# Graph attention over a 4096-node adjacency matrix: part of the int32-to-bit converts moves from VectorE to ScalarE

## What was changed

From the second pair on, two of the eight converts of every block run on ScalarE: units 3 and 7 of even blocks, units 1 and 5 of odd ones. ScalarE writes Sign(0.5 - x) as int8, so that an edge has all bits set and a non-edge has 0x01; `join` masks those with the block's bit in the same instruction. In ScalarE's order a convert of unit g stands after the signs of unit g + 2 of the block before, and that of unit 7 at the block's end. A second semaphore counts ScalarE's converts. ScalarE's last pair is taken out of its loop in the first layer.

```diff
+CONVERT_LATE = 2
...
+        def by_act(pair, u, g):
+            first = isinstance(pair, int) and pair == 0
+            return not first and g % 4 == (1 if u else 3)
...
 (SyncE, load)
-                        sp.wait_ge(stage_read, G - STAGES + 1)
+                        if g >= STAGES:
+                            wait_converted(sp, pair, u, g - STAGES)
+                        else:
+                            wait_converted(sp, *before(pair, u), g - STAGES + NG)
...
 (ScalarE)
+                def convert(pair, u, g):
+
+                    act.wait_ge(adj_in[g % STAGES], (2 * pair + u) * 32 + 16 * (g // STAGES + 1))
+                    if u:
+                        if g >= 2:
+                            act.wait_ge(edges_ready, pair * NG + (g - 1))
+                        to = oddbits[:, g % 2, :]
+                    else:
+                        to = edges(pair, g)
+                    act.activation(to.bitcast(I8), stage(g % STAGES), ACT.Sign, bias=half_one[:, :], scale=-1.0).then_inc(stage_read_act, 1)
...
+                        at = g - CONVERT_LATE
+                        if layer == 0 and not is_last(pair, u) and at >= 0 and by_act(pair + u, 1 - u, at):
+                            convert(pair + u, 1 - u, at)
+                        if first and not u:
                             continue
...
+                    if layer == 0 and not is_last(pair, u):
+                        for late in range(NG - CONVERT_LATE, NG):
+                            if by_act(pair + u, 1 - u, late):
+                                convert(pair + u, 1 - u, late)
...
-                blocks(act, signs_of)
+                blocks(act, signs_of, peel_last=layer == 0)
...
 (VectorE)
-                        dve.wait_ge(stage_read, unit(0, pair, 1, g) + 1)
+                        wait_converted(dve, pair, 1, g)
                         dve.wait_ge(pos_ready, unit(0, pair, 0, g) + 1)
-                        dve.tensor_tensor(edges(pair, g), edges(pair, g), oddbits[:, g % 2, :], ALU.bitwise_or).then_inc(edges_ready, 1)
+                        even, odd = edges(pair, g), oddbits[:, g % 2, :]
+                        if by_act(pair, 1, g):
+                            last = dve.scalar_tensor_tensor(out=even, in0=odd, scalar=BIT[1] * 0x01010101, in1=even,
+                                                            op0=ALU.bitwise_and, op1=ALU.bitwise_or)
+                        elif by_act(pair, 0, g):
+                            last = dve.scalar_tensor_tensor(out=even, in0=even, scalar=BIT[0] * 0x01010101, in1=odd,
+                                                            op0=ALU.bitwise_and, op1=ALU.bitwise_or)
+                        else:
+                            last = dve.tensor_tensor(even, even, odd, ALU.bitwise_or)
+                        last.then_inc(edges_ready, 1)
...
-                        if layer == 0 and not (final and u):
+                        if layer == 0 and not (final and u) and not by_act(pair + u, 1 - u, g):
                             convert(pair + u, 1 - u, g)
```

More of the change, by code:

```diff
@@ L122, in build @@
         minus_half = sb("minus_half", [P, T], F32)
+        half_one = sb("half_one", [P, 1], F32)
         offset = sb("offset", [P, BT], F32)
@@ L154, in build @@
         stage_read = sem("stage_read")
+        stage_read_act = sem("stage_read_act")
         edges_ready = sem("edges_ready")
@@ L313, in unit, with converted_by, wait_converted @@
             return (2 * pair + u) * NG + g + layer * NB * NG
+        def by_act(pair, u, g):
+            first = isinstance(pair, int) and pair == 0
+            return not first and g % 4 == (1 if u else 3)
+        def converted_by(pair, u, g, act):
+            per = NG // 4
+            done = sum(1 for k in range(g + 1) if k % 4 == (1 if u else 3))
+            acts = u * per + done
+            return pair * (2 * per) + (acts - 2 * per) if act else pair * (2 * (NG - per)) + (2 * per + u * NG + g + 1 - acts)
+        def wait_converted(eng, pair, u, g):
+            if isinstance(pair, int) and pair == 0:
+                eng.wait_ge(stage_read, u * NG + g + 1)
+            elif by_act(pair, u, g):
+                eng.wait_ge(stage_read_act, converted_by(pair, u, g, True))
+            else:
+                eng.wait_ge(stage_read, converted_by(pair, u, g, False))
         block = ctx.enter_context(nc.Block())
@@ L353, in _ @@
             pe.wait_ge(params_in, 16 * 9)
-            pe.wait_ge(cleared, 4)
+            pe.wait_ge(cleared, 5)
             for l in range(2):
@@ L474, in _ @@
             pool.memset(minus_half[:, :], -0.5).then_inc(cleared, 1)
+            pool.memset(half_one[:, :], 0.5).then_inc(cleared, 1)
             pool.memset(offset[:, :], MIX - 1.0).then_inc(offset_ready, 1)
             pool.wait_ge(offset_ready, 1)
-            pool.wait_ge(cleared, 3)
+            pool.wait_ge(cleared, 4)
             pool.affine_select(out=ident[:, :], in_=ident[:, :], compare_op=ALU.not_equal, fill=1.0,
@@ L685, in _ @@
                 act.wait_ge(vc_ready, layer + 1)
+                act.wait_ge(const_ready, 1)
                 group_signs(0, 0, 0)
@@ L787, in _ @@
             dve.wait_ge(params_in, 16 * 9)
-            dve.wait_ge(cleared, 3)
+            dve.wait_ge(cleared, 4)
             for l in range(2):
@@ L950, in bits @@
                     if layer == 0 and not u and not first:
-                        dve.wait_ge(stage_read, unit(0, pair, u, NG - 1) + 1)
+                        wait_converted(dve, pair, u, NG - 2)
+                        wait_converted(dve, pair, u, NG - 1)
                     if own and not (first and not u):
@@ L989, in bits @@
                         if layer == 0 and first and not u:
-                            dve.wait_ge(stage_read, g + 1)
+                            wait_converted(dve, pair, u, g)
                         if own:
@@ L996, in bits @@
                         if layer == 0 and is_last(pair, u) and g >= SLOTS[0]:
-                            dve.wait_ge(stage_read, NB * NG)
+                            wait_converted(dve, pair, u, NG - 3)
+                            wait_converted(dve, pair, u, NG - 1)
                         elif not (first and not u and g < SLOTS[layer]):
```

## What the kernel has to compute

```python
def _gat_layer(h, adj_mask, W_l, lw, lb, a):
    Wh = h @ W_l
    u = Wh @ L1 @ a
    v = Wh @ L2 @ a
    e = leaky_relu(u + v.T + c, negative_slope=ALPHA)
    scores = where(adj_mask, e, NEG_INF)
    att = softmax(scores, axis=1)
    return elu(att @ Wh)          # layers 2 and 3
# layer 1: the same attention, slope 0.01, bias instead of elu
h = maximum(layernorm(x), 0.0)
x = x + layer1(h, adj)
h = maximum(layernorm(x), 0.0)
x = x + concat([h, h1, h2]) @ mlp_w + mlp_b    # h1, h2: two more layers
```

## Where the time went without the edit

| what | value |
|---|---|
| median of 3 runs | 761.9 us (761.9 to 763.19) |
| profiled execution, its own time | 760.37 us |
| profiled execution, span | 758.4 us |
| busy over the span: TensorE, VectorE, ScalarE, GpSimd | 82%, 81%, 60%, 26% |
| chain of waits: TensorE, VectorE, issue | 46%, 22%, 10% |
| adjacency loads (q1): bytes, share of 16 DMA engines | 69.46 MB, 29.6% of the span |

### Its profile

The page is one execution under the profiler, slowest core; times in us unless marked ns, Lnnn a source line. Parts: engine busy times, 40 slices in busy tenths (PEclk is TensorE's granted clock), DMA queues, the critical chain, the costliest instruction groups (busy, mean ns, idle before and its releaser), DMA issues.

```text
span 758.4 us, 17597 instructions
## 1 busy us (share of the span) xinstructions
PE 621.5 (82%) x6579; PEld 589.2 (78%) x6579; DVE 613.5 (81%) x1096; ACT 455.9 (60%) x807; POOL 199.1 (26%) x204
## 2 busy tenths in 40 slices
PE   3926789788788778376999999989369999999985
PEld 2825678677688677266999999978269999999975
DVE  5779999999999994599977778874799779777782
ACT  2345695876668571267665876761458866767630
POOL 2946323413514424366000000001371000000000
PEclk9998999999999999689999999999699999999998
DMA  7998789899989500010000000100000000000000
GB/s 280 204 273 250 264 309 255 314 252 339 313 193 400 157 15 1 1 29 1 2 16 5 13 14 14 16 15 1 4 26 3 8 2 9 7 7 8 8 2 14
DMA packets 27320, 76.58 MB, mean 101 GB/s; under 512 B 15008, under 2 KB 16256, under 8 KB 18944
## 3 DMA queue, kind: packets, MB, share of 16 engines
q1 hardware_dynamic: 12096, 69.46, 29.6%
q10 hardware_dynamic: 15168, 6.34, 3.8%
HBM read 74.70 MB, written 1.10 MB: 100 GB/s over the span
## 4 chain that ended last, share of the span: by engine, by line
PE 46%; DVE 22%; issue 10%; POOL 3%; DMA 3%; DVEq 1%; ACT 1%; POOLq 0%; SPq 0%; ACTq 0%
PE ps L425 42%; DVE signs L831 3%; DVE room L980 3%; DVE room L1000 3%; DMA room<-adj_dram 3%; PE ps L392 3%; DVE oddbits L762 2%; DVE S L883 2%; DVE yf L968 2%; PE ps L379 1%; DVE S L888 1%; POOL S L557 1%; POOL num L566 1%; POOL X L563 1%; DVE num L891 1%
## 5 line engine op out<-in xcount | busy, mean ns | idle before, releaser
L425 PE MATMUL ps<-Y,room 128*128 128x195 bf16 x6144 | 554.5, 250 | 92.4 <-DVE room L980 53.6
L425 PEld LDWEIGHTS ps<-Y,room 128*128 128x128 fp8e4 x6144 | 529.4, 98 | 111.6 <-issue 89.9
L678 ACT ACTIVATE signs<-U,vc 128x512 int8 (+1 forms) x616 | 386.4, 709 | 70.3 <-DMA u_rows_dram<-vu 42.4
L1000 DVE SCALAR_TENSOR_TENSOR room<-mask,signs 128x512 uint32<-128x512 uint32 x192 | 134.5, 701 | 23.0 <-ACT signs L678 14.6
L980 DVE SCALAR_TENSOR_TENSOR room<-mask,room 128x512 uint32<-128x512 uint32 x192 | 142.5, 742 | 0.8
L883 DVE TENSOR_REDUCE S<-ps 128x260 f32<-128x780 f32 (+1 forms) x54 | 44.9, 872 | 69.1 <-PE ps L425 69.1
L831 DVE TENSOR_SCALAR signs<-U,nvc 128x512 uint8 (+1 forms) x152 | 88.3, 589 | 0.0
L495 POOL TENSOR_TENSOR whsum<-whsum,Wh 128x260 f32<-128x260 f32 (+1 forms) x26 | 21.4, 822 | 179.9 <-ACT Wh L631 179.1
L590 POOL TENSOR_TENSOR X<-X,yf 128x256 f32 (+2 forms) x27 | 19.1, 707 | 176.1 <-ACT yf L638 175.0
L615 ACT ACTIVATE hT<-ps 64x512 f32<-64x512 f32 (+1 forms) x27 | 14.7, 544 | 82.1 <-PE ps L379 82.1
L522 POOL TENSOR_TENSOR yf<-Wh,bd 128x260 f32<-128x260 f32 x48 | 44.2, 943 | 11.1 <-ACT bd L688 9.7
(11 more groups left out here) (88 smaller groups left out, 334.2 us busy)
## 6 DMA issues: line engine op xcount, KB each, us to landing
room<-adj_dram SPq DMA_DIRECT2D x64, 1024.0 KB, 8.8
U<-u_rows_dram ACTq DMA_DIRECT2D x17, 256.0 KB, 4.6
U<-u_rows_dram ACTq DMA_DIRECT2D x1, 1792.0 KB, 9.6
X<-x_dram SPq DMA_DIRECT2D x4, 256.0 KB, 3.7
out_dram<-X SPq DMA_DIRECT2D x7, 128.0 KB, 1.9
u_rows_dram<-vu ACTq DMA_DIRECT2D x17, 2.0 KB, 11.2
out_dram<-X SPq DMA_DIRECT2D x2, 64.0 KB, 1.6
rhs<-w_dram SPq DMA_DIRECT2D x1, 48.0 KB, 3.9
```

Of the source, the lines that this page charges most:

```text
L425: last = pe.matmul(bank(u, i)[:, k * PARTS * E1:(k + 1) * PARTS * E1], weights(s, which, jj, i), yhat(j, k), start=(j == 0 and k == 0), st ...
L678: last = act.activation(s8[:, jj * BW:(jj + 1) * BW], urow(pair, u), ACT.Sign, bias=vc[:, j:j + 1])
L1000: dve.scalar_tensor_tensor(out=slot(s, 0), in0=edges(pair, g), scalar=bit, in1=signs[:, g % TSLOTS, :], op0=ALU.bitwise_and, op1=ALU.bitwi ...
```

## Expected

VectorE set the first layer's pace, and ScalarE was expected to become the limit: 2 us more per pair, 5 us over two and a half pairs, less some 3 us in the second block, +2 us. Forecast 764 us, range 753 to 770.

## On the chip

New time over old: 1.009, so slower.

| what | before | after |
|---|---|---|
| median of the timed runs (4 each) | 762.27 us | 769.42 us (768.12 to 771.01) |
| ratio to before, 95% interval | 1 | 1.009 (1.007 to 1.0111) |
| profiled execution, its own time | 760.37 us | 769.06 us |
| profiled execution, span | 758.4 us | 767.3 us |
| VectorE busy over the span | 613.5 us | 596.4 us |

The kernel became slower by 0.9%, some 7 us. VectorE does have 17.1 us less to do, and the time is longer all the same. The first layer ends (ScalarE's first exponential of the second layer starts) at 318.21 us before and at 324.93 us after: 6.7 us.

The account below looks back on a forecast made before the run.

Parts of the forecast that it names:

- a sum of +2 us: Whole kernel: 5 us lost over two and a half pairs, less some 3 us won in the second block.
- VectorE sets the pace in the first layer, and gives away some 5 us per pair: First layer: VectorE busy 56.3 of about 60 us per pair; four of sixteen converts leave it, 1.33 us each.
- The masking adds little to the join: VectorE's join: the masking is one more operation in the same instruction, so it should add little; no size given.
- A convert on ScalarE takes about 2 us: ScalarE, first layer: a pass over 2048 columns takes at most 2.5 us, estimated 2 us, so 8 us per pair.
- ScalarE becomes the limit, since its wait for the store is fixed and only some 4 us of slack per pair are there: ScalarE, first layer: 6.94 us standstill fixed by the transfer; three converts, 6 us, meet 4.3 us of slack per pair.
- About 2 us more per pair: First layer, ScalarE as the limit: about 2 us more per pair, 5 us over two and a half pairs.
- the convert at the end of an odd block and its wait for a transfer: ScalarE's order: this convert may also wait for its transfer, pushing the next store of u later; no size given.
- Some 3 us won in the second block: Second block, where ScalarE has neither store nor fetch: some 3 us won, set against the loss.
- The convert in front of the fetch hides in the standstill: ScalarE's wait for its store of u, 6.94 us: only this convert, one of four per pair, hides there.

## Looking back

### Why the forecast of a slower kernel was right, and its size too small

The main cause of the 0.9%: ScalarE works in order, and the four converts per pair were put in front of and behind places where it stands still, so that everything after them, which VectorE and TensorE wait for, came late. In the chain of waits of the kernel after, 47 us on end (160.6 to 207.8 us) hold work of ScalarE and two transfers and none of VectorE. Two places carry the loss, and each was taken away by itself.

- **The convert at the end of an odd block (unit 7 of the next).** It needs a load that lands only then, and the next block's signs and copies stand behind it. The load itself can go out only when the convert of unit 3, which the change also puts on ScalarE, has freed its stage (162.68 us, landed 10.43 us later). With this one convert (unit 7) given back to VectorE, the kernel took 764.5 us, a ratio of 1.0005 (0.9985 to 1.0025) to the kernel before, in place of 1.009: some 6.5 us of 762. No run gave another convert back in its stead. That its place counts, and not only one convert fewer on ScalarE, rests on two other numbers: with only the even blocks' converts on ScalarE, two per pair and not three, but with unit 7, the ratio was 1.0036 (1.0015 to 1.0057), and ScalarE stood still for 13.3 us there for loads.
- **The standstill for the store of u.** ScalarE stores u, makes two units of signs and waits until the store has landed; the convert of unit 5 comes after that, and VectorE's join waited 10.5 us for it (three times 3.4 to 3.5 us). With the fetch moved behind unit 7, so that the store lands under more work, the changed kernel took 760.88 us, a ratio of 0.9983 (0.9965 to 1.0001): some 8 us. ScalarE does the same work in it, so it is the order and not the amount that cost them.
- **Both together** gave 755.39 us and 0.9893 (0.9844 to 0.9941), and the later fetch without any convert on ScalarE 0.999 (0.9971 to 1.0008). So nine converts off VectorE are worth about 1%, some 7 us, where VectorE does not have to wait for them; the change as made stands about twice that, some 15 us, above this kernel. The two effects add up within their intervals: 0.85% and 1.07% singly, 1.97% together.

The forecast was 764 us (753 to 770), 2 us more than before; the change cost 7 us, and 769.4 us lies at the upper end of that range. The direction came out for the reason given, that ScalarE's order has no room; but a sum of +2 us made it a narrow call, and the size was not foreseen. Point by point, what it had said:

- *VectorE sets the pace in the first layer, and gives away some 5 us per pair.* Right: its busy time fell by 17.1 us for twelve converts, and once the waits were gone nine of them, some 12 us, gave 7 us of time.
- *The masking adds little to the join.* Right: the joins with it took 0.69 and 0.68 us, those without 0.69 us.
- *A convert on ScalarE takes about 2 us.* Right: 1.99 us. The Trainium skill ("ScalarE: Activation LUTs", section "What ACT_TABLE_LOAD costs") gives about 1990 ns for an ACTIVATE of 2048 columns with a bias held per partition; the trace agrees.
- *ScalarE becomes the limit, since its wait for the store is fixed and only some 4 us of slack per pair are there.* Right in kind. The slack (the wait for TensorE's turn, 10.7 us over five blocks) went to 0.0, and the chain of waits shows ScalarE with 11% where it had 1%. But with the fetch moved the same work fitted without the loss, so what limited was ScalarE's order.
- *About 2 us more per pair.* Too small, and this is the term that was mis-sized. The spacing of TensorE's turns (one group of transposes per block), summed over an even and an odd block, changed by -0.7 us in the second pair, +3.6 us in the third and +4.6 us in the fourth. The sum had counted ScalarE's own busy time against its slack, where the cost was in waits that end late. It named the convert at the end of an odd block and its wait for a transfer, but gave it no price, and it left out that TensorE may not begin a block before ScalarE has copied the projection out of the bank: TensorE waited 10.1 us for that copy, against 0.3 us before. It also waited 5.7 us for ScalarE's copy of the turned block, not at all before, and 32 matmuls behind such a wait took 4.63 us in place of 2.90, at a granted clock of 0.50.
- *Some 3 us won in the second block.* Not there: TensorE's turn in that block came 0.5 us earlier (114.80 against 115.27 us).
- *The convert in front of the fetch hides in the standstill.* It was not shown by itself. In the changed kernel it ran at 160.52 us, in front of a standstill of 3.50 us (4.80 us before), so part of it hid.

The even blocks paid (up to 5.8 us more each) and the first two odd blocks won 2.2 us each. With only the even blocks' converts moved the kernel took a ratio of 1.0036, with only the odd blocks' 1.001 (0.9987 to 1.0034); the sum of the two is half of the loss. That the rest is one delay on top of the other fits the timeline, where the store of u goes out 6.5 us later, behind both a unit 7 and a unit 1, but no run set the two delays apart in the even block. Nor was it tried whether an earlier load for unit 7 (a fifth stage) would make its convert harmless on ScalarE.

### What to carry to other kernels

Before work is moved to an engine with idle time, read what ends that idle time: an engine that works in order and waits for a fixed transfer has, as this case shows it, no room for work that others need soon behind that wait, only in front of it. Work that itself has to wait for a load is no better there, for it puts its wait before everything that follows. A standstill that costs nothing now (moving the fetch in the kernel before changed nothing: 0.999, 0.9971 to 1.0008) can become a cost when work is added behind it, and is a thing to move first.

### What the hardware showed that was not expected

The store of u is 2 KB and lands after 11.3 us on the median in the kernel after (11.2 us before), longer than a load of 1 MB (8.8 us). While it is under way the DMA engines are partly busy and yet move little. The DMA view of the kernel before, 180 to 196 us in forty slices (busy share in tenths, then GB/s), with the store issued at 181.18 us:

```profile
DMA  9999995899999999961015936701979938542479
GB/s 451 430 389 410 430 225 205 328 430 348 430 451 228 452 370 369 205 41 20 0 41 82 61 41 61 61 0 41 225 184 184 184 102 164 102 82 61 184 328 492
```

From 187 us on the rate is 0 to 225 GB/s for some 8 us, at shares of up to 0.9, where it was mostly 350 to 450 before and rises again after the fetch has gone out (193.36 us). The packets from 180 to 196 us are 578 of under 512 B against 434 larger ones. The Trainium skill ("DMA: Bandwidth & Descriptors", Specifications) says that transfers below 512 B are done by read-modify-write; no run here shows that. Nor does one isolate whether the small pieces hold up the loads. A plainer reason is there too: between 187 and 195 us only two loads were issued (188.22 and 192.18 us), each of which had to wait until VectorE had converted a stage, so that little was asked for; the two landed after 9.9 and 9.0 us, hardly later than the median load.
